# Audio tower kernel: order of the input loads, row buffers and weight units

## The diff under test

The first group's input and the convolution weights are loaded ahead of the constants, and the raw weight units wait until all parameters have landed. The window norms are computed in two parts, the first eight sequences and the rest. There are three row (and position) buffers, so that a buffer waits for the rows of three groups ago. The factor 1/6 moves from the weights into the scales of the spline bases. Expert 0's six units are scaled straight into the block buffers, are not stored, and are not loaded again; the waits for the stores of the others go to the point where each expert's blocks are first wanted. The slots go from ten to eight. The order within a step changes on VectorE, TensorE, ScalarE and GpSimd. Every expert gets at least one tile; the number of tiles stays 66.

```diff
-        rows = [sb(f"rows{p}", [S, GB, TOPK, RW]) for p in range(2)]
+        rows = [sb(f"rows{p}", [S, GB, TOPK, RW]) for p in range(3)]
...
-            if due(g - 1):
-                act.wait_ge(rows_sent[p], nth(g - 2, p, GB * TOPK))
+            if due(g - 2):
+                act.wait_ge(rows_sent[g % 3], all_sent(g - 3))
...
+        def sp_raw(sp, n):
+            if n >= NWB:
+                return
+            old = n - SLOTS
+            if old >= NBLK:
+                sp.wait_ge(w_stored[old % SLOTS], stores(old))
+            sp.dma_start(wst[n % SLOTS][:], wraw[n]).then_inc(w_loaded[n % SLOTS], 16)
+
+        def sp_unit(sp, n):
+            q = n % SLOTS
+            sp.wait_ge(s["w_scaled_by_dve"], n + 1)
+            if n >= NBLK:
+                sp.dma_start(w_scaled[n], wst[q][:, 0:BLK]).then_inc(w_stored[q], 16)
+            sp_raw(sp, n + AHEAD)
...
-            nc.vector.scalar_tensor_tensor(w3, w3, 1.0 / 6.0, scaler, ALU.mult, ALU.mult
-                                           ).then_inc(s["w_scaled_up"], 1)
+            to = wb[n][:, 0:NB] if n < NBLK else w3
+            nc.vector.tensor_tensor(to, w3, scaler, ALU.mult).then_inc(s["w_scaled_by_dve"], 1)
...
+        PARTS = ((0, EARLY), (EARLY, B))
...
             sp.dma_start(xt[:], xtok).then_inc(xt_loaded, 16)
+            sp_group(sp, 0)
+            sp.dma_start(wc[:], wconv).then_inc(n_ld, 16)
             sp.dma_start(cst[:], consts).then_inc(n_ld, 16)
-            sp.dma_start(wc[:], wconv).then_inc(n_ld, 16)
-            sp_group(sp, 0)
             sp.dma_start(wa[:], wattn).then_inc(n_ld, 16)
             sp.dma_start(ba[:], battn).then_inc(n_ld, 16)
             sp.dma_start(wg[:], wgate).then_inc(n_ld, 16)
+            held(sp)
             for n in range(AHEAD):
-                sp.dma_start(wst[n][:], wraw[n]).then_inc(w_loaded[n], 16)
+                sp_raw(sp, n)
+            for k in range(NBLK):
+                sp.dma_start(wb[k][:, NB], wbase[k]).then_inc(blk_loaded[k], 16)
...
-            load_block(0, blk0, None)
...
                 pe_v(pe, it - 1)
+                pe_logits(pe, it - 2)
                 pe_scores(pe, it - 1)
-                pe_logits(pe, it - 2)
                 pe_o(pe, it - 1)
...
                 pool_rstd2(pool, it - 2)
-                pool_rows(pool, it - 3, 0, GB)
+                pool_rows(pool, it - 3, 0, GB * TOPK)
                 pool_rstd1(pool, it)
-                pool_rows(pool, it - 3, GB, GB * TOPK)
...
-                dve_weight(dve, it, 0)
                 dve_shift2(dve, it - 2)
-                dve_weight(dve, it, 1)
+                for i in range(4):
+                    dve_weight(dve, it, i)
+                if it == 1:
+                    dve_window_scale(dve, 1)
+                dve_y(dve, it)
                 dve_ids(dve, it - 2)
-                dve_weight(dve, it, 2)
-                dve_weight(dve, it, 3)
-                dve_y(dve, it)
+                dve_h(dve, it)
                 dve_v(dve, it - 1)
-                dve_h(dve, it)
+                dve_logits(dve, it - 2)
+                dve_max(dve, it - 2)
                 dve_am(dve, it - 1)
-                dve_logits(dve, it - 2)
+                dve_index(dve, it - 2)
+                dve_hot(dve, it - 2)
                 dve_stats1(dve, it)
-                dve_max(dve, it - 2)
                 dve_moments1(dve, it)
-                dve_index(dve, it - 2)
                 dve_h2(dve, it - 1)
-                dve_hot(dve, it - 2)
-                dve_hb(dve, it)
                 dve_stats2(dve, it - 1)
                 dve_shift1(dve, it)
-                dve_gates(dve, it - 2)
                 dve_moments2(dve, it - 1)
                 dve_place(dve, it - 2)
+                dve_gates(dve, it - 2)
                 dve_rows(dve, it - 2)
+                dve_hb(dve, it)
                 dve_weight(dve, it, 4)
```

More of the change, by code:

```diff
@@ L35 @@
 NWB = NE * NBLK
-WPS = -(-NWB // NSTEP)
+WPS = 5
+NWG = 48
+SLOTS = 8
 AHEAD = 6
+EARLY = 2 * GB
 EPS_LN = 1e-5
@@ L41 @@
 H_GRID = 2.0 / 5
-ROOT3 = 3.0 ** 0.5
+ROOT_HALF = 0.5 ** 0.5
+ROOT_SIXTH = 6.0 ** -0.5
 assert NT % 2 == 0 and NG % 2 == 0
@@ L129, in audio_tower @@
         tile_new = sb("tile_new", [1, NT + 1], I32)
+        wb = [sb(f"wb{k}", [D, KC, D]) for k in range(NBLK)]
+        wst = [sb(f"wst{q}", [D, RAW]) for q in range(SLOTS)]
         held_by[0] = groups_memory
@@ L173, in audio_tower @@
         placek = [sb(f"placek{p}", [S, GB, TOPK, NE]) for p in range(2)]
-        pos = [sb(f"pos{p}", [S, GB * TOPK], I32) for p in range(2)]
+        pos = [sb(f"pos{p}", [S, GB * TOPK], I32) for p in range(3)]
         start_at = [sb(f"start_at{p}", [D, NE]) for p in range(2)]
-        wst = [sb(f"wst{q}", [D, RAW]) for q in range(2 * WPS)]
         groups_memory.close()
         held_by[0] = ctx
-        wb = [sb(f"wb{k}", [D, KC, D]) for k in range(NBLK)]
         xr = [sb(f"xr{p}", [TS, D]) for p in range(2)]
@@ L220, in audio_tower @@
         place_ps = bank[7][:, 64:64 + (GB + 1) * NE].rearrange("p (b n) -> p b n", b=GB + 1)
-        wsq_ps = bank[7][0:S, 0:B]
+        wsq_ps = [bank[k][0:S, 0:B] for k in (7, 3)]
         wvo_ps = bank[6][:, 0:D]
@@ L252, in audio_tower @@
         h2_stored = [sem(f"h2_stored{p}") for p in range(2)]
-        rows_sent = [sem(f"rows_sent{p}") for p in range(2)]
+        rows_sent = [sem(f"rows_sent{p}") for p in range(3)]
         row_loaded = [sem(f"row_loaded{p}") for p in range(2)]
         tag_loaded = [sem(f"tag_loaded{p}") for p in range(2)]
-        w_loaded = [sem(f"w_loaded{q}") for q in range(2 * WPS)]
-        w_stored = [sem(f"w_stored{q}") for q in range(2 * WPS)]
+        w_loaded = [sem(f"w_loaded{q}") for q in range(SLOTS)]
+        w_stored = [sem(f"w_stored{q}") for q in range(SLOTS)]
         blk_loaded = [sem(f"blk_loaded{k}") for k in range(NBLK)]
@@ L266, in nth, with all_sent, stores @@
             return 8 * each * (n - p + 2)
+        def all_sent(g):
+            return 16 * GB * TOPK * (g // 3 + 1)
+        def stores(n):
+            return 16 * len([u for u in range(n % SLOTS, n + 1, SLOTS) if u >= NBLK])
         NPARAM = 5
@@ L286, in sp_group, with sp_expert_stored @@
             sp.dma_start(xs[p][:], x2[:, g * GB * L:(g + 1) * GB * L]).then_inc(x_loaded[p], 16)
-        def sp_weights(sp, it):
[L290 to L300, removed]
+        def sp_raw(sp, n):
[11 more added lines that the diff above has]
+            sp_raw(sp, n + AHEAD)
+        def sp_weights(sp, it):
+            for n in range(it * WPS, min(it * WPS + WPS, NWG)):
+                sp_unit(sp, n)
+        def sp_expert_stored(sp, e):
+            for n in range((e + 1) * NBLK - SLOTS, (e + 1) * NBLK):
+                if n >= NBLK:
+                    sp.wait_ge(w_stored[n % SLOTS], stores(n))
         def sp_h2(sp, g):
@@ L309, in sp_h2, with unit @@
                          ).then_inc(h2_stored[p], 16)
+        def unit(n):
+            w3 = wst[n % SLOTS][:, 0:BLK].rearrange("p (c o) -> p c o", c=NB)
+            return w3, wst[n % SLOTS][:, BLK:RAW].unsqueeze(1).broadcast_to([D, NB, D])
         def dve_weight(dve, it, i):
             n = it * WPS + i
-            if n >= NWB:
+            if n >= NWG:
                 return
[L316 to L319, removed]
-            nc.vector.scalar_tensor_tensor(w3, w3, 1.0 / 6.0, scaler, ALU.mult, ALU.mult
-                                           ).then_inc(s["w_scaled_up"], 1)
+            dve.wait_ge(w_loaded[n % SLOTS], 16 * (n // SLOTS + 1))
+            w3, scaler = unit(n)
+            to = wb[n][:, 0:NB] if n < NBLK else w3
+            nc.vector.tensor_tensor(to, w3, scaler, ALU.mult).then_inc(s["w_scaled_by_dve"], 1)
+        PARTS = ((0, EARLY), (EARLY, B))
         def pe_setup(pe):
-            pe.wait_ge(s["xsq_ready"], 1)
-            pe.matmul(wsq_ps, const("band", L), xsq[:], start=True, stop=True).then_inc(s["window_sums"], 1)
+            for part, (lo, hi) in enumerate(PARTS):
+                pe.wait_ge(s["xsq_ready"], part + 1)
+                pe.matmul(wsq_ps[part][:, lo:hi], const("band", L), xsq[:, lo:hi], start=True, stop=True
+                          ).then_inc(s["window_sums"], 1)
             pe.matmul(wvo_ps, wa[:, D:2 * D], wa[:, 3 * D:4 * D], start=True, stop=True)
@@ L372, in pe_kq @@
                 pe.wait_ge(s["am_ready"], g)
+            else:
+                pe.wait_ge(s["wsq_ready"], 2)
             pe.matmul(qT_ps, wa[:, 2 * D:3 * D], xnT[p][:], start=True, stop=True).then_inc(s["q_done"], 1)
@@ L422, in pe_x2T @@
             for b in range(GB):
-                mm = pe.transpose(x2T_ps[:, b * S:(b + 1) * S], rows[p][:, b, 0, 0:D],
+                mm = pe.transpose(x2T_ps[:, b * S:(b + 1) * S], rows[g % 3][:, b, 0, 0:D],
                                   const("ident", S)[:, 0:S])
@@ L458, in act_squares @@
             act.wait_ge(xt_loaded, 16)
-            nc.scalar.activation(xt[:], xt[:], ACT.Square).then_inc(s["x_squared"], 1)
```

(91 more changed lines are left out.)

33 lines of the change are left out of this document (16 added, 17 removed).

## What the kernel has to compute

```python
# x: (32, 125, 64); D = 128, window 9, S = 117 tokens per sequence, all f32
sq = sum(x * x, -1); wsq = sliding sum of sq over 9
scale = where(sqrt(wsq) < 1, 1, 1 / (sqrt(wsq) + 1e-7))
h = relu(tanh(conv(x, kernel) * scale) + bias)            # (32, 117, 128)
xn = layernorm(h); k, v, q = xn @ Wk + bk, ...            # linear attention with decay 0.9
h = h + (memory of q over k, v) @ Wo + bo
xt = layernorm(h).reshape(-1, 128)                        # 3744 tokens
topw, sel = top_k(xt @ gate_w.T, 2); topw = softmax(topw) # 8 experts
def kan(x, base, spline, scaler):
    return silu(x) @ base.T + einsum('nic,oic->no', b_splines(x), spline * scaler[..., None])
for i in range(8):
    ey = kan(kan(xt, 1st) * kan(xt, 2nd), 3rd)            # 128 -> 256 -> 128
    out += gate_i * ey
```

## Where the time went without the edit

| what | value |
| --- | --- |
| median of 3 runs | 1052.35 us (1050.19 to 1053.54) |
| profiled execution | 1053.04 us, span 1051.3 us |
| mean granted TensorE clock | 0.945 |
| busy: TensorE, VectorE, ScalarE, GpSimd | 952.8, 855.0, 627.8, 253.7 us |
| share of the chain that ended last: TensorE, VectorE, DMA | 83%, 6%, 5% |
| expert matmuls in that chain (L996 and L1008) | 50% and 25% |
| DMA over the span | 98.07 MB, mean 93 GB/s |

### One profiled run, no edit

The page is one execution under the profiler, slowest core; times in us unless marked ns, Lnnn a source line. Parts: engine busy times, 40 slices in busy tenths (PEclk is TensorE's granted clock), DMA queues, the critical chain, the costliest instruction groups (busy, mean ns, idle before and its releaser), DMA issues.

```text
span 1051.3 us, 26729 instructions
## 1 busy us (share of the span) xinstructions
PE 952.8 (91%) x7952; PEld 926.0 (88%) x7952; DVE 855.0 (81%) x1816; ACT 627.8 (60%) x1466; POOL 253.7 (24%) x220
## 2 busy tenths in 40 slices
PE   0888786339999999999999999999999999999995
PEld 0777675339999999999999999999999999999994
DVE  1686866738988888888888888888888888888864
ACT  1234324148766777766677776677776677776642
POOL 0234666510212111112111112111122211111222
PEclk9988876559999999999999999999999999999998
DMA  8799998463100100000103486200000000000000
GB/s 231 278 414 346 344 327 331 162 195 93 30 10 10 13 13 10 10 10 10 13 10 102 123 259 187 57 11 12 10 10 10 12 11 13 10 10 10 8 9 8
DMA packets 57207, 98.07 MB, mean 93 GB/s; under 512 B 9245, under 2 KB 38141, under 8 KB 57053
## 3 DMA queue, kind: packets, MB, share of 16 engines
q1 hardware_dynamic: 42426, 89.29, 24.7%
q0 software_dynamic: 14752, 8.44, 5.9%
HBM read 270.52 MB, written 35.97 MB: 292 GB/s over the span
## 4 chain that ended last, share of the span: by engine, by line
PE 83%; DVE 6%; DMA 5%; ACT 2%; issue 2%; POOL 1%; SPq 0%; POOLq 0%; DVEq 0%; ACTq 0%
PE bank L996 50%; PE bank L1008 25%; PE bank L345 3%; DMA routed<-rows,pos 3%; DMA wg<-wgate 2%; PE bank L450 1%; ACT rows L521 1%; PE bank L985 1%; PE bank L397 1%; PE bank L438 1%; POOL routed L596 1%; DVE st L659 1%; PE bank L386 0%; ACT y L473 0%; DVE topi L806 0%
## 5 line engine op out<-in xcount | busy, mean ns | idle before, releaser
L996 PE MATMUL bank<-feat_in,wb 128*128 128x128 f32 x4752 | 543.9, 276 | 2.9 <-DVE feat_in L1329 2.9
L996 PEld LDWEIGHTS bank<-feat_in,wb 128*128 128x128 f32 x4752 | 538.3, 193 | 3.3 <-DVE feat_in L1329 3.2
L1008 PE MATMUL bank<-wb,feat_mid 128*128 128x128 f32 x2376 | 279.0, 277 | 6.6 <-DVE feat_mid L1375 6.6
L1008 PEld LDWEIGHTS bank<-wb,feat_mid 128*128 128x128 f32 x2376 | 273.3, 194 | 7.0 <-DVE feat_mid L1375 7.0
L1177 POOL DMA_INDIRECT out<-ye,tag x66 | 117.2, 1776 | 490.1 <-ACT ye L1115 456.1
L1088 ACT ACTIVATE g<-bank 128x256 f32<-128x256 f32 x66 | 25.3, 384 | 233.3 <-PE bank L996 233.3
L1369 DVE SCALAR_TENSOR_TENSOR feat_mid<-u_mid,p_mid 128x256 f32<-128x256 f32 x264 | 94.5, 420 | 2.2
L1056 ACT ACTIVATE dist_mid<-u_mid 128x256 f32<-128x256 f32 x264 | 87.5, 405 | 1.4 <-DVE u_mid L1337 1.4
L1185 POOL DMA_DIRECT2D tag<-routed x66 | 37.5, 569 | 187.0 <-DMA out<-ye,tag 170.8
L1355 DVE TENSOR_TENSOR a_mid<-a_mid,m_mid 128x1024 f32<-128x1024 f32 x66 | 80.7, 1222 | 1.0 <-ACT a_mid L1106 1.0
L1363 DVE SCALAR_TENSOR_TENSOR p_mid<-a_mid,z_mid 128x1024 f32<-128x1024 f32 x66 | 80.5, 1220 | 0.1
(11 more groups left out here) (132 smaller groups left out, 952.2 us busy)
## 6 DMA issues: line engine op xcount, KB each, us to landing
wb<-w_scaled SPq DMA_DIRECT2D x396, 512.0 KB
wst<-wraw SPq DMA_DIRECT2D x48, 576.0 KB, 8.5
wb<-wbase SPq DMA_DIRECT2D x396, 64.0 KB
w_scaled<-wst SPq DMA_DIRECT2D x48, 512.0 KB, 7.7
xr<-routed SPq DMA_DIRECT2D x66, 64.0 KB, 1.9
xs<-x SPq DMA_DIRECT2D x8, 250.0 KB, 6.6
out<-h SPq DMA_DIRECT2D x8, 234.0 KB
tag<-routed POOLq DMA_DIRECT2D x66, 1.0 KB, 2.0
```

The costliest lines, as they stand in the source:

```text
L996: mm = pe.matmul(hid_ps[p][k // 2][:, k % 2, :], wb[k][:, c, :], feat_in[p][:, c, :], start=(c == 0), stop=(c == KC - 1))
L1008: mm = pe.matmul(y_ps[p], feat_mid[p][:, c, f, :], wb[4 + f][:, c, :], start=(f == 0 and c == 0), stop=(f == 1 and c == KC - 1))
```

## Measured

The edit saved 2.9% of the run time.

| | before | after |
| --- | --- | --- |
| median | 1052.94 us (1050.19 to 1053.84, 4 runs) | 1021.58 us (1020.84 to 1024.45, 4 runs) |
| span of the profiled execution | 1051.3 us | 1018.8 us |
| last parameter lands | 20.45 us | 17.59 us |
| first norm's power in step 3 (GpSimd) | 86.52 us | 76.51 us |
| the same in step 7 | 165.47 us | 143.41 us |

The ratio is 0.9711, 95% interval 0.9685 to 0.9738: 31 us faster, outside the range of the prediction and more than one and a half times what it forecast. All of it lies ahead of the experts: their first matmul comes 31.9 us earlier, and the stretch behind it is as long as before. "The first norm's power" is GpSimd's one small operation of the first norm. It comes once a step, so the text measures the steps from one such power to the next.

The account below looks back on a forecast made before the run. It took TensorE's own order, nearly as long as the wait for sent rows, to pace the groups' steps, and TensorE to bound the experts. 1052.35 - 7.5 - 9 - 2 = about 1034 us, range 1024 to 1046 us.

Parts of the forecast that it names:

- the start: Before the first convolution: parameters land after about 12.5 us, not 20.45, and the convolution moves with them; 7.5 us gained.
- the middle: Groups' steps: buffers together with the new call order gain 1.5 us a step over six steps, 9 us.
- the end: End of the groups' stage: shift2 no longer stands behind a weight unit; about 2 us gained.
- the expert tiles: Behind the first 228 us: bound by TensorE, whose work stays the same; nothing counted.
- Three buffers alone give little: Groups' steps: without the 7.29 us wait for sent rows, TensorE's own order holds the next tanh nearly as late.
- The gain comes from taking the statistics out from before the choice: Groups' steps: first norm's statistics (0.86 us a step), moments and residual add leave the path before the expert choice.
- Not reloading expert 0 gives nothing: At the first expert matmuls: the first 72 already run without a stall, so 0 us gained.
- The DMA engines hold it below 2 us a step: Groups' steps: nearly full DMA engines and eight slots for ten keep the gain at 1.5 us, below the full 2.
- the rival that the later raw units slow every step: Groups' steps: late raw loads stretch eight steps by 2 us, 16 us lost, about 1059 us; slower given 0.06.

Follow-up runs that it names:

- the new start alone: Kernel before with only the new input load order, raw units behind all parameters and norms in two parts: 1045.93 us against 1051.88.

## Afterwards

### Why the prediction was wrong

It forecast 1034 us (1024 to 1046), faster, with three terms: 7.5 us at the start, 9 us in the middle, 2 us at the end. The direction was right. The kernel took 1021.58 us, 31.4 us less than before, where the three terms add up to 18.5 us. Nothing was counted for the expert tiles, and rightly: from their first matmul to the end it is 823.6 us before and 823.0 after. A "step" below is a quarter of the time from the first norm's power of step 3 to that of step 7, and the "drain" is the time from there to the first expert matmul.

**Main cause of the outcome.** The groups' stage ran at the pace of a loop through GpSimd: first norm's power, four indirect transfers of a group, the landing 6.5 to 7.3 us after the last of them starts, the next rows in a buffer used two groups ago, then tanh and the next first norm; 20.0 us in the step read. The third row buffer takes the landing out of the loop, and the new place of the transfers, ahead of the power, takes them out of the way from that power both to the landing and to the second norm. On the kernel before, the third buffer alone gave 11.8 us, the new order of the calls alone 15.9 us, both 21.9 us of the 31.4 us. Within the order, moving GpSimd's four transfers alone gave 9.8 us. That these runs open one loop, and not several things at once, rests on the traces and on the parts overlapping (11.8 and 15.9 us apart, 21.9 together).

**"Three buffers alone give little", the step that failed.** It was argued that TensorE, working through its own order of convolution, attention and routing, would hold the next tanh to nearly the same moment. The third buffer alone gave 11.8 us. Part of TensorE's step, though, was time in which it waited: 16.8 us in eight steps for the expert choice and 10.2 us for rows. A nearly equal end time does not show an independent bound, since one step's late rows make the next step's late convolution. The buffer alone made the step 18.2 us in place of 19.7 and the drain 57.8 us in place of 62.2.

**"The gain comes from taking the statistics out from before the choice".** Wrong as a cause. That move alone (with TensorE's logits ahead of its scores) made the kernel 16.7 us slower (1068.61 us): it put the choice between the landing of the rows and the first norm, inside the loop. Together with the moved transfers it gave 13.5 us, where the moved transfers alone gave 9.8. The prediction read the call order on VectorE and TensorE, the two that the description of the kernel names as deciding a step, and passed over GpSimd's, where one moved line mattered more.

**The middle's size, 9 us (1.5 us a step over six).** This term was mis-sized. Buffers and order together measure 21.9 us, against 11 us forecast for the middle and the end: 2.9 us a step from step 3 to step 7 (19.74 to 16.87) and 7.6 us in the drain, for which the prediction had 2 us, put down to the second norm's shift no longer standing behind a weight unit. Of the 7.6 us, 7.5 lie between the last power of the first norm and the last of the second (24.0 us before, 16.5 with buffers and order), so in the waits of the same loop; behind it the time is the same (38.2 and 38.1 us). That shift's new place was not tried apart.

**The start, 7.5 us.** Measured 5.9 us for the new start alone. The inputs were priced at the DMA rate, to land by 12.5 us. They landed at 17.6 us: from 10 to 20 us the DMA share was 0.35 (117 GB/s), and the small gate weights, issued last, landed last. Why the rate fell off stays open. So the parameters came 2.9 us earlier, not 7.5, and the first convolution 3.4 us. The rest of the 5.9 us comes behind that: in the kernel with the new start alone the first norm's power comes 6.5 us earlier than before, with a first convolution of 7.56 us in place of 10.48. How fast that convolution runs differs between executions, as told with the hardware below, so some of this gain hangs on luck.

**"Not reloading expert 0 gives nothing".** This holds as far as it can be seen. From the landing of the last row to the first expert matmul it is 10.2 us in the kernel before, with the reload, and 10.4 us in the changed kernel, without it, and in both that matmul waited for its bases and not for a block. No run took the reload away by itself. Storing the six units again in the changed kernel cost nothing that can be measured (ratio to before 0.9710 against 0.9711). New order, buffers and new start add up to 27.8 us from separate runs, 3.6 us short of the measured 31.4; with an uncertainty of 2 to 3 us in each, whether that is noise, expert 0's stores or the parts helping one another stays open. The factor 1/6 and the eight slots were not tried apart.

**"The DMA engines hold it below 2 us a step", and the rival that the later raw units slow every step.** The step gained 2.9 us with ten slots and all stores kept, and 3.0 us in the changed kernel (16.72), so neither the DMA engines nor the eight slots held it below 2. The DMA share did rise to 1.0, and the new start alone did lengthen the step a little (20.1 us against 19.7), yet 3.1 MB more of stores cost at most some 3 us, where 8.3 us was the price at 380 GB/s. A share of 1.0 was no bound by itself. In the step shown GpSimd paces the changed kernel, from power to power 16.72 us (76.51 to 93.23), with no idle time beyond 1.1 us at once. Twice in the chain of waits a store and the load behind it take that place (9.69 and 8.35 us from 101.50 us on, 8.14 and 8.54 us from 149.40 us on). A raw unit is loaded into a slot once the store from that slot has landed, so the eight slots look like the next limit, as the prediction had feared; that was not tested. VectorE waited 0.5 to 1.1 us for the fifth unit in three steps (before its units at 119.58, 135.53 and 153.00 us), and each of the four steps from step 3 on is shorter than before (16.2 to 17.4 us against 19.2 to 20.3). Of the earlier ones, one is longer: from the second power to the third it is 13.9 us, where it was 12.8.

### What to carry to other kernels

When two paths seem equally long, check that they are independent: follow the late event once round, through every engine's own order, until it comes back to itself. The engine that only issues transfers belongs in that walk; work placed behind a small operation on it delays both the transfers and whatever frees their buffers. A reordering that removes a visible wait can lengthen the loop behind it, as it did here by 16.7 us, so it should be tried together with what opens the loop.

### What the runs showed of the hardware

**Issuing an indirect transfer takes longer beside VectorE's weight units.** In the first three groups of the changed kernel the first three transfers take 1.64 to 2.00 us each on GpSimd, nearly all later ones 0.97 or 0.98. VectorE's timeline has the units just there, 63.4 to 69.3 us:

```profile
63.43 1.22 DVE L352 TENSOR_TENSOR wst<-wst 128x1024 f32<-128x1024 f32 x1
64.56 0.16 DVE L752 SCALAR_TENSOR_TENSOR shift<-mv,rstd 117x4 f32<-117x4 f32 x1
64.64 4.63 DVE L352 TENSOR_TENSOR wst<-wst 128x1024 f32<-128x1024 f32 x4
```

and GpSimd's timeline of the same kernel:

```profile
63.95 1.64 POOL L645 DMA_INDIRECT routed<-rows,pos  x1 [0.98 <-issue]
65.89 2.00 POOL L645 DMA_INDIRECT routed<-rows,pos  x1 [0.30 <-issue]
68.19 1.92 POOL L645 DMA_INDIRECT routed<-rows,pos  x1 [0.30 <-issue]
70.41 0.97 POOL L645 DMA_INDIRECT routed<-rows,pos  x1 [0.30 <-issue]
```

In the next step that is (1.71 + 1.98 + 1.96) - 3 x 0.98 = 2.7 us of the 16.7. Where VectorE stood still between two units, from 119.05 to 119.58 us, the transfer that started at 119.07 took 0.97 us, between two that took 1.98 and 1.30. The Trainium skill, "SBUF — State Buffer", section "SBUF: two separate sides", says that a VectorE operation with two SBUF inputs, if it starts first, keeps a GpSimd operation that reads SBUF off the port pair that they share until it is done. The trace agrees with that in place and sign; that it is the cause is not shown, as no run took the units away.

**The first convolution runs at either of two speeds.** Its 40 records took 10.48 us in the kernel before and 6.86 us after. The weight loads of TensorE show where it changes, first in the kernel before:

```profile
28.84 1.74 PEld L345 LDWEIGHTS bank<-wc,xs 128*117 128x117 f32 x8 [0.24 <-issue]
...
36.90 4.81 PEld L345 LDWEIGHTS bank<-wc,xs 128*117 128x117 f32 x30 [0.24 <-issue]
```

and after:

```profile
22.65 1.81 PEld L380 LDWEIGHTS bank<-wc,xs 128*117 128x117 f32 x8
...
25.41 4.31 PEld L380 LDWEIGHTS bank<-wc,xs 128*117 128x117 f32 x30 [0.24 <-issue]
```

The spacing goes from 0.22 to 0.14 us a record, 12 us after the engine's first work before and 4 us after it after, with nothing before it but idleness in both, and a granted clock that reads 1.00 throughout. It does not go with the kernel: the changed kernel with expert 0 stored needed 10.49 us, the new start alone 7.56, and of the eight kernels with the old start six show the faster spacing for most of it. What it costs shows at the first norm's power. With the old start that came at 41.01 us with the slow convolution and at 39.89 with a fast one (three row buffers alone), as the window norms and four weight units end nearly as late there; with the new start it came at 37.33 us with the slow one and at 33.95 with the fast one. So the new start was worth 3.7 us between the two slow traces and 5.9 us between the two fast ones, and of the 10.0 us between the traces of before and after at step 3 between 1.1 and 3.4 us are this speed and no work of the change. Why it differs stays open.
